# A fused relational-attention and graph-attention kernel: bias rows of 128, new engine orders, merged first loads, a split first projection, and the edge mask by ScalarE

## The chip, the cores and the metric

One Trainium2 chip, 8 cores. Each core computes 4 of the 32 graphs by itself, without exchange, and the metric is the device time in microseconds (us) of the slowest core. Lower is better.

## The reference

The input x is 32 graphs of 256 tokens with 128 features, and adj an integer 256x256 matrix for each graph (in the data only 0 and 1). Two layers follow one another.

Layer 0 (relational attention, 8 heads of 16): q = x Wq + bq, k = x Wk + bk; attn = softmax(q k^T / 4). For each relation code r of 4, v_r = x Wv[r] + bv[r], and the output sums (attn * (adj == r)) v_r. Then h = LN(x + out Wo + bo), and h = LN(h + gelu(h W1 + b1) W2 + b2).

Layer 1 (graph attention, two hops): twice, with W1 and then W2, Wh = h W; e = leaky_relu(Wh a_1 + (Wh a_2)^T); entries with adj <= 0 are set to -9e15; a softmax along the first token axis; h = att Wh. Then h = LN(residual + h), and h = LN(h + relu(h wf1 + b) wf2 + b).

## The kernel before, in words

Everything stays on chip between one load of the inputs and four stores of the results. All matmuls of floats are fp32, which the trace shows as two matmul records each. Every engine has its own instruction list, and the order in each list is written out in the code: `program(more)` of the tensor block and of the vector block (lines 599 and 799), the straight list at the end of the scalar block (lines 336 to 357) and the one of the gpsimd block (line 247). A wait on a semaphore stops all that is behind it in its engine's list. There is no planner at run time. One branch on the data (line 625) takes `program(False)` where adj holds only 0 and 1, as here.

The stages for one graph b, by the names in the code:

- `project(b)` (L373) makes q and k in one PSUM bank, and ScalarE's `keep_qk(b)` (L255, L258) adds the biases and writes q twice, once with the odd and once with the even heads scaled to zero, so that a matmul over a strip of 32 rows holds one head. `project(0)` waits for two loads (x of graph 0, w_early), `keep_qk(0)` for a third (cols), and `project(1)` to `project(3)` for one load of the other three graphs.
- `scores(b, c)` (L412): 8 score tiles of 256 columns, on strips of 32 rows of the array, four strips beside each other. VectorE's `reduce_max` (L646) takes the row maxima from PSUM. GpSimd's `split_max` (L211, L213) writes each maximum as a sum of two bf16 numbers, `turn_max` (L424) transposes these by four bf16 matmuls, and ScalarE's `max_copy` (L268) keeps the result.
- `scores_t(b, c)` (L437, L442): the transposed scores, again on strips of 32 rows, 512 columns a tile, with the negated maxima added by a bf16 matmul of ones. ScalarE's `exp_unit` (L275) and VectorE's `mask` (L664) follow.
- `values(b, q)` (L456): attention times values, on strips of 32 or 16 columns of the array.
- `attention_sum`, `turn`, `hidden`, `ff_sum`, `front_wh`, `front`, `back` use the whole 128x128 array. Where a sum begins, `go_around` (L496) puts the residual into PSUM by two transposes and then, three times for a graph, the bias by one bf16 matmul (L500) whose contraction has 3 rows: the fp32 bias as three bf16 parts, against ones. VectorE makes these parts in the first microseconds (L828 to L835).
- VectorE takes the layer norms' statistics (`statistics`, L734, L738), ScalarE the inverse deviation by Ln and Exp (`inverse_std`, L286, L289), VectorE the `norm` (L745).
- In layer 1, `edges_in` (L322) and `edges` (L780, L785) make the attention logits; `edges` adds `hidden_bias`, a bf16 mask of 0 or -2^53 for every pair of tokens, which GpSimd's `hide` (L224) makes once from adj. `exps` (L328), `weigh` (L796), `back` (L578, L584) follow.
- Gelu and Exp lie in different tables of ScalarE: `gelu_table()` and `exp_table()` (L305, L308) load them, four times each.
- `finish(b)` (L755, L761) is the last layer norm, in two passes of VectorE, and behind it SyncE stores the graph's result (L199).

The loads are all issued by SyncE, one behind the other (L183 to L196): x of graph 0, w_early, cols, the biases, x of graphs 1 to 3, adj, the value weights, their biases (spread over 128 partitions), late weights. Four to five microseconds of `keep_busy` (L364), 11 matmuls of ones, run on TensorE while the first loads are under way.

## Time and profile before

| what | us |
|---|---|
| median of 3 runs | 126.05 (125.99 to 126.28) |
| the profiled execution, its own time | 127.05 |
| its span on the slowest core, core 0 | 125.2 |
| spans of the other cores | 123.7 to 124.7 |
| TensorE busy | 110.7 |
| VectorE busy | 91.8 |
| ScalarE busy | 83.3 |
| GpSimd busy | 12.8 |

The span is the time from the first to the last instruction of a core, and 1.85 us of the execution lie outside it. A busy time is the union of an engine's instructions; matmuls are pipelined and their ends are modelled, so that a matmul's duration holds about 0.17 us after its last column and the time from start to start is the better measure. The chain of waits is followed back from the last instruction, at each step to what released it.

### The profile page before, as it was taken

How to read it: one execution, taken by the hardware profiler on the slowest of the kernel's cores; microseconds unless marked ns; L12 is line 12 of the kernel's file. 1: busy time of each engine (PE TensorE's matmuls, PEld its weight loads, DVE VectorE, ACT ScalarE, POOL GpSimd, SP SyncE). 2: the span in 40 equal slices, each digit the busy share in tenths (PEclk: the TensorE clock that was granted, in tenths of full speed). 3: DMA queues.
4: the chain of work that ended last, by engine and by line, in shares of the span. 5: the costliest groups of instructions: out<-in, count | busy, mean ns of one | idle time of the engine just before them, and what ended most of it. 6: DMA issues, size and time to landing. Idle time of an engine off the chain costs nothing.

```text
span 125.2 us, 2498 instructions; the slowest of 8 cores (123.7 to 125.2 us)
## 1 busy us (share of the span) xinstructions
PE 110.7 (88%) x948; PEld 78.1 (62%) x948; DVE 91.8 (73%) x250; ACT 83.3 (67%) x181; POOL 12.8 (10%) x24
## 2 busy tenths in 40 slices
PE   6929899989999999999999999894999899999910
PEld 6915654545554556446565789774866789898800
DVE  0484999899978995899989135855889689943470
ACT  4045931660668759967689999799888976765410
POOL 6000099900010001000000000000000000000000
PEclk9999999999999999999999999999999999999999
DMA  2997794000000000000000000000000000011011
GB/s 65 130 303 158 156 246 165 2 0 5 0 0 3 5 0 0 5 3 0 0 5 0 0 0 5 0 0 0 3 0 0 0 0 8 0 42 42 5 42 52
DMA packets 2453, 4.54 MB, mean 36 GB/s; under 512 B 387, under 2 KB 1798, under 8 KB 2310
## 3 DMA queue, kind: packets, MB, share of 16 engines
q1 hardware_dynamic: 2438, 4.34, 14.0%
q8 instruction: 9, 0.15, 0.6%
q14 instruction: 6, 0.05, 0.1%
HBM read 3.82 MB, written 0.52 MB: 35 GB/s over the span
## 4 chain that ended last, share of the span: by engine, by line
PE 63%; DVE 15%; ACT 10%; DMA 5%; issue 3%; SPq 1%; DVEq 0%
PE bank L456 9%; PE pair L533 7%; DVE row_max L646 7%; PE pair L546 6%; PE pair L437 6%; DMA x_t<-in_x_t 5%; PE pair L412 5%; PE bank L533 3%; DVE probs_one L664 3%; PE bank L546 3%; PE pair L514 3%; ACT hid L315 2%; PE pair L578 2%; PE pair L584 2%; PE pair L496 2%
## 5 line engine op out<-in xcount | busy, mean ns | idle before, releaser
L664 DVE SCALAR_TENSOR_TENSOR probs_one<-adj_in,probs 128x1024 f32<-128x1024 int32 x16 | 19.2, 1216 | 3.0 <-ACT probs L275 3.0
L646 DVE TENSOR_REDUCE row_max<-pair 128x4 f32<-128x1024 f32 x16 | 18.9, 1219 | 2.5 <-PE pair L412 2.4
L275 ACT ACTIVATE probs<-pair 128x1024 f32<-128x1024 f32 x16 | 16.0, 1022 | 6.5 <-PE pair L442 6.5
L546 PE MATMUL pair<-w_late,hid 128*128 128x128 f32 x96 | 13.0, 281 | 0.0
L533 PE MATMUL pair<-heads_qk,w_late 128*128 128x256 f32 x48 | 12.4, 384 | 0.4 <-ACT heads_qk L294 0.4
L546 PEld LDWEIGHTS pair<-w_late,hid 128*128 128x128 f32 x96 | 11.7, 191 | 0.9
L315 ACT ACTIVATE hid<-pair,cols 128x256 f32<-128x256 f32 x24 | 9.8, 473 | 3.0 <-PE pair L533 3.0
L456 PE MATMUL bank<-probs,v_base 128*32 128x256 f32 x128 | 10.2, 388 | 0.6 <-DVE v_one L638 0.5
L412 PE MATMUL pair<-heads_qk 32*128 32x256 f32 x128 | 9.2, 399 | 0.9 <-DVE row_max L646 0.7
L456 PE MATMUL bank<-probs_one,v_one 128*16 128x256 f32 x128 | 9.9, 379 | 0.0
L734 DVE BATCH_NORM_STATS2 stat<-pair 128x6 f32<-128x128 f32 x24 | 5.9, 289 | 4.9 <-PE pair L546 3.5
L533 PEld LDWEIGHTS pair<-heads_qk,w_late 128*128 128x128 f32 x48 | 8.3, 190 | 1.8 <-ACT heads_qk L294 1.1
L437 PE MATMUL pair<-heads_qk 32*128 32x512 f32 x64 | 9.1, 639 | 0.3 <-DVE row_max L646 0.3
L255 ACT ACTIVATE heads_qk<-bank,q_bias,cols 128x256 f32<-128x256 f32 x8 | 4.1, 562 | 7.3 <-PE bank L373 7.3
L412 PEld LDWEIGHTS pair<-heads_qk 32*128 32x128 f32 x128 | 5.9, 184 | 4.3 <-issue 3.0
L268 ACT COPY max_t<-pair 128x512 bf16<-128x512 bf16 x4 | 2.3, 584 | 9.2 <-PE pair L424 9.2
L328 ACT ACTIVATE v_base<-hid,neg_top 128x256 f32<-128x256 f32 x16 | 7.9, 499 | 0.5 <-DVE neg_top L785 0.5
L745 DVE TENSOR_SCALAR heads_qk<-pair,mean_var,inv_std 128x128 f32<-128x128 f32 x18 | 6.4, 404 | 1.8 <-ACT inv_std L289 1.8
L224 POOL TENSOR_SCALAR hidden_bias<-adj_in 128x2048 bf16<-128x2048 int32 x1 | 7.1, 7087 | 0.0
L780 DVE SCALAR_TENSOR_TENSOR hid<-hid 128x256 f32<-128x256 f32 x16 | 6.0, 416 | 1.2 <-ACT hid L322 1.2
L286 ACT ACTIVATE inv_std<-mean_var,eps 128x2 f32<-128x2 f32 x16 | 4.6, 290 | 3.0 <-DVE mean_var L738 2.9
L456 PEld LDWEIGHTS bank<-probs,v_base 128*32 128x32 f32 x128 | 2.9, 108 | 5.9 <-issue 4.0
(129 smaller groups left out, 211.8 us busy)
## 6 DMA issues: line engine op xcount, KB each, us to landing
adj_in<-in_adj_t SPq DMA_DIRECT2D x1, 1024.0 KB, 8.4
w_late<-in_w_late SPq DMA_DIRECT2D x1, 768.0 KB, 15.6
w_late<-in_w_late SPq DMA_DIRECT2D x1, 512.0 KB, 12.4
out_t<-result SPq DMA_DIRECT2D x4, 128.0 KB, 1.8
x_t<-in_x_t SPq DMA_DIRECT2D x1, 384.0 KB, 6.2
wv<-in_w_v SPq DMA_DIRECT2D x1, 256.0 KB, 9.8
bvb<-in_bv SPq DMA_DIRECT2D x2, 128.0 KB, 13.2
x_t<-in_x_t SPq DMA_DIRECT2D x1, 128.0 KB, 2.3
```

The source lines that it names most:

```text
L224: nc.gpsimd.tensor_scalar(hidden_bias[:].rearrange("p b c i -> p (b c i)"), adj_in[:].rearrange("p b c i -> p (b c i)"), 0.0, HIDDEN, ALU. ...
L275: nc.scalar.activation(probs[:, b % 2, q, :], pair[at % 3][:].rearrange("p g i -> p (g i)"), ACT.Exp).then_inc(exp_done, 1)
L315: nc.scalar.activation(hid[b][:, c, :], (X_BANK, Y_BANK)[half][b][:, at:at + N], (ACT.Gelu, ACT.Relu)[f], bias=cols[:, col:col + 1]).then_ ...
L328: last = nc.scalar.activation(att[b][:, c, :], edge[b][:, c, :], ACT.Exp, scale=-1.0, bias=neg_top[b][:, c:c + 1], accum_out=total[b][:, c ...
L412: last = nc.tensor.matmul(banks[g][:, N * j:N * j + N], heads_qk[b][two, j, 128 * c:128 * c + 128], heads_qk[b][two, 2, :], start=True, st ...
L437: nc.tensor.matmul(banks[g], heads_qk[b][two, 2, 128 * c:128 * c + 128], heads_qk[b][two, 0:2, :].rearrange("p j i -> p (j i)"), start=Tru ...
L456: last = nc.tensor.matmul(PV_BANK[32 * g:32 * g + m, N * grp:N * grp + N], w, rhs, start=group_start, stop=True, skip_group_check=True)
L533: last = nc.tensor.matmul((X_BANK, Y_BANK)[half][b][:, at:at + N], (w1, wf1)[f][:, 128 * c:128 * c + 128], ff_in[b], start=True, stop=True)
L546: last = nc.tensor.matmul(X_BANK[b][:, 128 * t:128 * t + 128], hid[b][:, c, 128 * t:128 * t + 128], (w2, wf2)[f][:, c, :], start=False, st ...
L646: nc.vector.tensor_reduce(row_max[:, b % 2, c, 2 * half:2 * half + 2, :].rearrange("p g j -> p (g j)"), pair[at % 3][:].rearrange("p g (j ...
L664: nc.vector.scalar_tensor_tensor(out=heads(probs_one[:, q, :]), in0=code, scalar=1.0, in1=src, op0=ALU.is_equal, op1=ALU.mult).then_inc(ma ...
L745: last = nc.vector.tensor_scalar(unit[b][:, c, :], token_sum(b, n, c), mean_var[b][:, c, 0:1], inv_std[b][:, c:c + 1], ALU.subtract, ALU.mult)
```

## The change

1. **Bias rows.** `bias_rows` has 128 partitions, of which 125 are zeros, and the bias matmul contracts over 128 rows of ones, not 3. The split into bf16 parts moves from VectorE to GpSimd, with three instructions a round in place of two; a memset of zeros is added.
2. **Orders.** The lists of TensorE, ScalarE and VectorE are written anew; they are described as orders that count passages between full and tiled matmuls. ScalarE's has three gelu tables in place of four.
3. **First loads.** x of graph 0, w_early and cols come in one load of 128 rows of 2,152 bytes. x of graph 1 comes by itself as the second load, the first two value weights and their (ready spread) biases as the third, then the biases, then x of graphs 2 and 3, adj, late weights, and the rest. `keep_busy` has 7 matmuls.
4. **First projection.** q and k of graph 0 go to two banks (`project_part`); ScalarE keeps q (`keep_q`), VectorE keeps k (`keep_k`).
5. **Row maxima.** The two heads of a strip share one set of 32 columns, so `turn_max` has two transposes, `max_copy` half the columns, and `scores_t` picks a head's maximum by a 0/1 matrix `sel`, in halves of 256 columns.
6. **Edge mask.** ScalarE takes the sign of adj - 0.5 (`take_signs`), VectorE's `hide` makes 0 or -2^53 of it, bf16 to bf16 in place.
7. **Last norm.** `finish` is cut into `centre` (no wait for the inverse deviation) and `finish`.

```
+                sp.dma_start(first[:], a["first"]).then_inc(first_in, 16)
+                sp.dma_start(x_rest[:, 0, :], a["x_t"][:, 0:N]).then_inc(x_in[0], 16)
+                sp.dma_start(v_weights[:, :, 0:2, :], a["v_first"]).then_inc(v_in, 16)
                 sp.dma_start(bias_rest[:].rearrange("p n d -> p (n d)"), a["biases"]).then_inc(biases_in, 16)
-                sp.dma_start(x_t[:, 1:B, :], a["x_t"][:, N:B * N].rearrange("d (b i) -> d b i", i=N)).then_inc(
-                    x_in[1], 16)
+                sp.dma_start(x_rest[:, 1:B - 1, :], a["x_t"][:, N:(B - 1) * N].rearrange(
+                    "d (b i) -> d b i", i=N)).then_inc(x_in[1], 16)
                 sp.dma_start(adj_in[:], a["adj_t"]).then_inc(adj_in_sem, 16)
...
+                def split_biases():
+                    pool.wait_ge(biases_in, 16)
+                    for k in range(2):
+                        nc.gpsimd.tensor_copy(bias_parts[:], bias_rest[:]).then_inc(bias_step, 1)
...
-                value_weights(); split_max(0); spread_a(); hide(); split_max(1); split_max(2); split_max(3)
+                value_weights(); split_biases(); split_max(0); split_max(1); spread_a(); split_max(2); split_max(3)
...
+                def take_signs():
+                    act.wait_ge(adj_in_sem, 16)
+                    nc.scalar.activation(hidden_bias[:].rearrange("p b c i -> p (b c i)"),
+                                         adj_in[:].rearrange("p b c i -> p (b c i)"), ACT.Sign,
+                                         bias=mhalf[:, 0:1]).then_inc(signs_ready, 1)
...
+                keep_q(); keep_qk(1); keep_qk(2); keep_qk(3); count_odd(); max_copy(0); exp_unit(0, 0); exp_unit(0, 1)
+                exp_unit(0, 2); take_signs(); exp_unit(0, 3); max_copy(1); exp_unit(1, 0); inverse_denominators(0)
...
+                inverse_std(1, 0); exp_unit(3, 2); keep_turned(1, 0); exp_unit(3, 3); gelu_table()
+                hidden_act(1, 0, 0); edges_in(0, 0); hidden_act(1, 0, 1); exp_table(); exps(0, 0)
+                inverse_denominators(3); inverse_std(2, 0); inverse_std(1, 1); second_input(0); keep_turned(2, 0)
+                inverse_std(3, 0); gelu_table(); hidden_act(2, 0, 0); keep_turned(1, 1); keep_turned(3, 0)
+                edges_in(0, 1); hidden_act(2, 0, 1); hidden_act(3, 0, 0); edges_in(1, 0); hidden_act(3, 0, 1)
+                exp_table(); exps(0, 1); inverse_std(2, 1); exps(1, 0); keep_turned(2, 1); inverse_std(0, 2)
...
                 def scores_t(b, c):
...
+                    for j in range(2):
+                        for g in range(4):
+                            two = slice(32 * g, 32 * g + 32)
+                            nc.tensor.matmul(banks[g][:, N * j:N * j + N], heads_qk[b][two, 2, 128 * c:128 * c + 128],
+                                             heads_qk[b][two, j, :], start=True, stop=False)
+                        for g in range(4):
+                            two = slice(32 * g, 32 * g + 32)
+                            last = nc.tensor.matmul(banks[g][:, N * j:N * j + N], sel[two, j, :], max_t[b][two, :],
+                                                    start=False, stop=True)
...
-                        nc.tensor.matmul(SUM_BANK[n][b][:, 0:N], ones_bf[0:3, :], bias_rows[:, BIAS[n]].rearrange(
+                        nc.tensor.matmul(SUM_BANK[n][b][:, 0:N], ones_bf[:], bias_rows[:, BIAS[n]].rearrange(
...
+                    values(1, 2, more); hidden(0, 0, 0); scores(3, 1); hidden(0, 0, 1); turn_max(2)
+                    values(1, 3, more); scores_t(2, 0); ff_sum(0, 0, 0); scores_t(2, 1); ff_sum(0, 0, 1); turn_max(3)
...
-                keep_busy(11)
-                project(0); project(1); scores(0, 0); project(2); scores(0, 1); project(3); scores(1, 0)
+                keep_busy(7)
+                project_part(0); project_part(1); project(1); scores(0, 0); project(2); scores(0, 1); project(3)
+                scores(1, 0); make_values(0); scores(1, 1); sum_odd(); turn_max(0); make_values(1); scores_t(0, 0)
...
+                def hide():
+                    dve.wait_ge(signs_ready, 1)
+                    flat = hidden_bias[:].rearrange("p b c i -> p (b c i)")
+                    nc.vector.tensor_scalar(flat, flat, -1.0, -HIDDEN / 2, ALU.add, ALU.mult).then_inc(hidden_ready, 1)
...
+                    statistics(0, 0); mask(1, 2); norm(0, 0); reduce_max(3, 0, 0); mask(1, 3); reduce_max(3, 0, 1)
+                    hide(); reduce_max(3, 1, 0); spread_denominators(1, more); reduce_max(3, 1, 1); mask(2, 0)
...
+                    statistics(0, 3); centre(0); statistics(1, 3); finish(0); centre(1); statistics(2, 3); finish(1)
+                    centre(2); finish(2); statistics(3, 3); centre(3); finish(3)
```

## Rows read from the trace of the kernel before

**Rows 1.** The page's slices: GB/s moved in each of 40 slices (3.13 us each).
```profile
GB/s 65 130 303 158 156 246 165 2 0 5 0 0 3 5 0 0 5 3 0 0 5 0 0 0 5 0 0 0 3 0 0 0 0 8 0 42 42 5 42 52
```

**Rows 2.** Busy time by stretch: from:to length, each engine's us (instructions), PE clock, DMA.
```profile
8.80:23.60 14.80, 13.64 (x110) 8.75 (x110) 11.77 (x16) 8.31 (x14) 8.12 (x7) 1.00 0.66 168
23.60:38.70 15.10, 14.12 (x172) 7.33 (x171) 14.19 (x20) 7.31 (x12) 2.15 (x5) 1.00 0.01 1
48.00:80.00 32.00, 31.91 (x304) 21.26 (x300) 22.71 (x58) 27.15 (x50) 0.00 (x0) 1.00 0.01 2
80.00:98.00 18.00, 14.96 (x87) 12.16 (x88) 13.98 (x64) 16.83 (x48) 0.00 (x0) 1.00 0.00 0
98.00:119.30 21.30, 21.30 (x149) 18.63 (x148) 14.68 (x64) 13.91 (x44) 0.00 (x0) 1.00 0.04 14
```

**Rows 3.** The chain of waits at the start: start us, duration us, what.
```profile
2.52 6.24 DMA x_t<-in_x_t
...
11.09 1.24 DVE row_max L646
...
13.58 1.24 DVE row_max L646
```

**Rows 4.** Timeline, TensorE's first instructions: start us, us, engine line op, tiles, count.
```profile
1.05 4.64 PE L364 MATMUL bank<-ones_w 128*128 128x128 f32 x22 [1.05 <-DVE ones_w L817]
```

**Rows 5.** The chain of waits around two sums of graph 3 and 1.
```profile
74.25 0.22 PE pair L496 x2
74.47 0.21 PE pair L500
74.68 1.09 PE pair L514 x8
75.77 0.89 PE pair L546 x8
```

**Rows 6.** One source line, the bias matmul: count, ns min/median/max, first and last start.
```profile
L500 PE MATMUL pair<-bias_rows,ones_bf x9: 277/278/278, 58.6 to 117.1; 3*128 3x256 bf16 x9
...
L500 PE MATMUL bank<-bias_rows,ones_bf x3: 277/277/278, 34.9 to 101.7; 3*128 3x256 bf16 x3
```

**Rows 7.** The chain of waits from 79 to 88 us: the table loads on it.
```profile
81.22 1.28 ACT L305
...
84.83 1.28 ACT L308
```

**Rows 8.** The chain of waits at 44 us: the transposes of the maxima.
```profile
44.49 0.33 PE pair L424 x4
```

**Rows 9.** Timeline: the last row maxima of graph 3, and `scores_t(2, 0)`.
```profile
44.56 2.35 DVE L646 TENSOR_REDUCE row_max<-pair 128x4 f32<-128x1024 f32 x2 [0.17 <-PE pair L412]
...
46.67 1.14 PE L437 MATMUL pair<-heads_qk 32*128 32x512 f32 x8
```

**Rows 10.** Groups by line and shape: busy us, mean ns of one, idle before.
```profile
L664 DVE SCALAR_TENSOR_TENSOR probs_one<-adj_in,probs 128x1024 f32<-128x1024 int32 x16 | 19.2, 1216 | 3.0 <-ACT probs L275 3.0
...
L224 POOL TENSOR_SCALAR hidden_bias<-adj_in 128x2048 bf16<-128x2048 int32 x1 | 7.1, 7087 | 0.0
...
L263 ACT ACTIVATE probs_one<-adj_in,mhalf 128x2048 f32<-128x2048 int32 x1 | 2.0, 2002 | 0.0
...
L828 DVE CAST bias_parts<-bias_rest 3x384 bf16<-3x384 f32 x2 | 0.6, 316 | 0.0
...
L219 POOL TENSOR_TENSOR wv<-wv 128x128 f32<-128x128 f32 x1 | 0.5, 454 | 12.6 <-DMA bvb<-in_bv 12.6
```

**Rows 11.** Timeline of the last graph's end.
```profile
117.28 2.05 PE L546 MATMUL pair<-w_late,hid 128*128 128x128 f32 x16
...
119.50 0.49 DVE L734 BATCH_NORM_STATS2 stat<-pair 128x6 f32<-128x128 f32 x2
120.02 0.25 DVE L738 BATCH_NORM_AGGREGATE mean_var<-stat 128x2 f32<-128x6 f32 x2
...
120.93 0.61 DVE L755 SCALAR_TENSOR_TENSOR heads_qk<-pair,mean_var,rows 128x128 f32<-128x128 f32 x2 [0.67 <-ACT inv_std L289]
```

More of the change, by code:

```diff
@@ L122, in build @@
         unit = [as_tokens(t[:, 2, :]) for t in heads_qk]
-        hop_first = [x_t[:, b, :] for b in range(B)]
+        hop_first = x_t
         att = [t[:].rearrange("p c h d -> p c (h d)") for t in v_base]
@@ L250, in _, with keep_q @@
                 act.preload_act_table_set("natural_log_exp_and_others")
+                def keep_q():
+                    act.wait_ge(first_mm, 1)
+                    for odd in range(2):
+                        last = nc.scalar.activation(heads_qk[0][:, odd, :], FIRST_BANK[0][:, 0:N], ACT.Identity,
+                                                    bias=q_bias[:, odd:odd + 1],
+                                                    scale=cols[:, COL_SCALE + odd:COL_SCALE + odd + 1])
+                    last.then_inc(first_qk, 1)
                 def keep_qk(b):
-                    act.wait_ge(proj_mm, b + 1)
+                    act.wait_ge(proj_mm, b)
                     for odd in range(2):
@@ L405, in scores @@
                 def scores(b, c):
-                    if c == 0:
-                        pe.wait_ge(qk_ready, b + 1)
+                    if b == 0 and c == 0:
+                        pe.wait_ge(first_qk, 2)
+                    elif c == 0:
+                        pe.wait_ge(qk_ready, b)
                     banks = banks_free("S", b, c)
@@ L432, in scores_t @@
                         if b == 0:
[L433 removed]
+                            pe.wait_ge(sel_ready, 1)
                     banks = banks_free("T", b, c)
[L435 to L443 removed]
+                    for j in range(2):
[7 more added lines that the diff above has]
+                                                    start=False, stop=True)
                     last.then_inc(st_mm, 1)
@@ L599, in program @@
                 def program(more):
-                    make_values(3); scores_t(0, 1); more_values(more); values(0, 0, more); values(0, 1, more)
-                    scores(2, 0); values(0, 2, more); values(0, 3, more); scores(2, 1); turn_max(1); prepare()
-                    scores_t(1, 0); attention_sum(0); scores_t(1, 1); values(1, 0, more); scores(3, 0); turn(0, 0)
-                    values(1, 1, more); hidden(0, 0, 0); values(1, 2, more); scores(3, 1); turn_max(2)
-                    hidden(0, 0, 1); values(1, 3, more); scores_t(2, 0); ff_sum(0, 0, 0); ff_sum(0, 0, 1)
@@ L605, in program @@
-                    scores_t(2, 1); turn_max(3); values(2, 0, more); values(2, 1, more); scores_t(3, 0); turn(0, 1)
-                    values(2, 2, more); values(2, 3, more); front_wh(0, 0); attention_sum(1); front(0, 0)
-                    scores_t(3, 1); values(3, 0, more); values(3, 1, more); attention_sum(2); turn(1, 0)
-                    values(3, 2, more); hidden(1, 0, 0); values(3, 3, more); turn(2, 0); hidden(1, 0, 1); back(0, 0)
-                    hidden(2, 0, 0); ff_sum(1, 0, 0); hidden(2, 0, 1); front_wh(0, 1); attention_sum(3)
@@ L622, in _ @@
-                make_values(0); scores(1, 1); sum_odd(); turn_max(0); make_values(1); scores_t(0, 0); make_values(2)
+                    scores(2, 0); more_values(more); values(0, 0, more); values(0, 1, more); scores(2, 1)
+                    values(0, 2, more); turn_max(1); values(0, 3, more); scores_t(1, 0); prepare(); scores_t(1, 1)
+                    attention_sum(0); values(1, 0, more); scores(3, 0); values(1, 1, more); turn(0, 0)
+                    values(1, 2, more); hidden(0, 0, 0); scores(3, 1); hidden(0, 0, 1); turn_max(2)
@@ new lines, in program @@
+                    values(1, 3, more); scores_t(2, 0); ff_sum(0, 0, 0); scores_t(2, 1); ff_sum(0, 0, 1); turn_max(3)
+                    values(2, 0, more); scores_t(3, 0); values(2, 1, more); values(2, 2, more); values(2, 3, more)
+                    turn(0, 1); attention_sum(1); front_wh(0, 0); scores_t(3, 1); values(3, 0, more); turn(1, 0)
+                    attention_sum(2); hidden(1, 0, 0); front(0, 0); hidden(1, 0, 1); values(3, 1, more)
+                    values(3, 2, more); values(3, 3, more); ff_sum(1, 0, 0); ff_sum(1, 0, 1); back(0, 0)
@@ L864 @@
     scale = np.stack([even, 1 - even]) * np.float32(DH ** -0.5)
+    part_row = np.arange(D) % 32
+    pick = np.stack([(part_row == j) | (part_row == 2 + j) for j in range(2)]).astype(np.float32)
     take = np.zeros((2, D), np.float32)
```

264 lines of the change are left out of this document (127 added, 137 removed).

## The prediction, made before the result was known

> **What bounds the kernel now.** I read the busy times by stretch first, then the chain of waits, then the timeline where the two disagree. The reader is to see a different bound in each stretch. Until 13 us the chain runs over a load: x of graphs 1 to 3 lands at 8.77 us, the first `reduce_max` starts at 11.09 and the third, the first of the next score unit, at 13.58 [rows 3]. From there to about 38 us VectorE leads, 14.19 of 15.1 us busy at the end of that stretch. From 48 to 80 us TensorE leads with 31.91 of 32 us. From 80 to 98 us ScalarE leads, 16.83 of 18, and TensorE stands idle for 3.04 us. From 98 to 119.3 us TensorE is full again [rows 2]. Then comes a tail of VectorE and ScalarE on the last graph [rows 11]. I therefore price each edit by the stretch it falls into.
>
> The sum below is made against the profiled execution, 127.05 us with a span of 125.2; the median shown, 126.05, lies 1.00 lower. That core's start was the latest of the eight, so I take the same gain off the median.
>
> **The change part by part.**
>
> *First loads and first projection.* The order of work makes `scores(0, 1)` wait for the x of graphs 2 and 3, which is now the fifth load as before, but with more ahead of it: 269 + 128 + 256 + 4.5 + 256 = 914 KB up to its end, against 128 + 128 + 12 + 4.5 + 384 = 657. At 303 and 130 GB/s, the slices in which the old load ran [rows 1], the 257 KB cost 0.85 to 2.0 us. I take 1.2, so it lands at about 9.97. From landing to the first reduction the chain took 11.09 - 8.77 = 2.32 us for a projection and a score unit [rows 3]; the third reduction then starts at 12.3, against 13.58: a gain of 1.3. The first two reductions no longer need that load, and must be ready earlier: the merged load should land at about 4.2; the 14 warm-up records end at 1.05 + 14 x 0.20 = 3.9, as 22 took until 5.5 [rows 4]; four projection records at the warm-up's pace, each twice as wide, last 1.7; q on ScalarE and k on VectorE go beside each other, then a score unit, so that the first reduction starts near 8 and the third, 2.49 later [rows 3], is free from 10.5. The load decides. Bounds: the gain is 2.49 minus the delay of the load, hence 0.5 at 130 GB/s and 2.5 with no delay; I would not put it below 0. What follows moves along one to one, as VectorE has no reserve there [rows 2].
>
> *Bias rows.* In the chain a bias takes 0.21 us itself, and the eight matmul records behind it 1.09, where eight records behind full matmuls take 0.89 [rows 5]: 0.41 in all. With 128 rows it is a full matmul of 256 bf16 columns. An fp32 record of 128 columns takes 0.89 / 8 = 0.11 [rows 5], four of them 0.44, while four bf16 records of 128 columns take 0.33 with a passage among them [rows 8]; so the new bias takes 0.22 at most, at the fp32 pace, and 0.11 at half the cost a column, which I take. That leaves 0.30 for each (0.19 at the other end). There are 12 [rows 6]. The first, at 34.9, is under VectorE's lead, and one more falls into ScalarE's stretch; ten count: 3.0 us. Ends: 1.9 for ten at 0.19, 3.6 for all twelve at 0.30. The split moves to GpSimd: two multiplications of 384 elements at 384 / 2048 of 7.09 us each, two additions between 0.45 and 1.36 and four copies that I bound by the same [rows 10], 5.4 to 10.8 us in all. They stand in GpSimd's list in front of `split_max(0)`, which has its input at about 14.7; behind it wait `turn_max(0)` and the first exponentials. From about 8 us the split ends between 13.4 and 18.8: nothing to some 3 us late for TensorE, which does `scores(1, 1)` until about 17 in any case. I take nothing and keep 2 us for the upper end.
>
> *Orders of TensorE.* In both lists as written I counted each step from one kind of matmul to another (32-row strips for the scores, narrow column strips for the values, the whole array for the rest): 44 before, 44 after. The 24 passages into and out of the bias go away by the rows, not by the order. So the order itself is worth 0 in passages.
>
> *Tables.* ScalarE's list has three gelu tables for four: two loads of 1.28 us fewer, and the two on the chain at 81.2 and 84.8 [rows 7] stand in just the stretch where TensorE idles 3.04 us [rows 2]. The gain is between 0 (the new order makes other waits) and 2.6; I take 2.0. `take_signs` adds 2.0 us to ScalarE (`count_odd` is the same pass over the same 2,048 integers [rows 10]) between two exponentials at about 26 us, where ScalarE is busy for 7.31 of 15.1 us [rows 2]; the exponential behind it is needed two masks and a reduction later. Nothing, and 1 us if that cover is gone.
>
> *Maxima.* Two transposes of four go: half of 0.33 minus its passage, 0.1 each, for the two in TensorE's stretch 0.2 [rows 8]. The halves of `scores_t` stream the same columns.
>
> *Edge mask.* GpSimd's 7.09 us [rows 10] were beside everything. VectorE now has one more pass, in front of the reduction for which `scores_t(2, 0)` waits. That reduction ended 45.7, `scores_t(2, 0)` began at 46.67 [rows 9], so 0.9 us are free. No row shows a bf16 pass of this size. From above: the mask's 1,024 elements take 1.216, twice that is 2.4. From below: the cast of 384 elements in 0.316 [rows 10], which has a fixed part, gives 1.0 for 2,048 if half of it is fixed. I take 1.3, the end nearer by kind of operation, hence a loss of 0.4 (0 to 1.5). The Trainium skill (VectorE: DVE Perf Modes, section "The perf-mode tier table") gives 693 ns for a scalar operation over 2,048 bf16 elements in SBUF; by that the pass would fit into the free 0.9 us and the sum would be 0.4 better.
>
> *Tail.* The last `centre`, 0.61 us, now runs beside Ln and Exp, which take from 120.3 to 120.9 [rows 11]: 0.6. The one before no longer holds VectorE until 119.50, where TensorE ended at 119.33: 0.2. Together 0.8 (0.5 to 0.9).
>
> Sum: 1.3 + 3.0 + 2.0 + 0.2 + 0.8 - 0.4 = 6.9 us. 127.05 - 6.9 = 120.15 for a profiled run, **119.15** for the median.
>
> **The rivals.**
>
> *The other engines take over.* TensorE gets shorter in 48 to 98 us, but ScalarE, 27.15 of 32 us and then 16.83 of 18, is close behind [rows 2], and the new lists may set new waits. Then only the biases from 48 to 70 us and after 98 count, seven at 0.30, with start and tail: 2.1 + 1.3 + 0.8 - 0.4 = 3.8, or 122.25. For it: ScalarE's share. Against it: two table loads less are just what ScalarE needs.
>
> *The start brings nothing.* The load of graphs 2 and 3 lands 2.5 us later, as all value weights for codes 0 and 1 go first. Then 5.6 remain: 120.5. The slices show 130 GB/s at the lowest, which speaks for 2.0 at most. The Trainium skill (DMA: Bandwidth & Descriptors, section "Specifications") has transfers under 512 bytes below line rate; the merged load takes away 128 rows of 96 bytes, which no run here shows by itself, and by it the load would come earlier than I put it.
>
> *Everything falls into place.* TensorE's idle 3.04 us go entirely and the load is not late: 1.0 + 1.2 more, 116.9.
>
> *Slower: TensorE stays at the lower clock.* The first records run 0.20 us apart for 128 columns, twice the 0.11 of later [rows 4, 5], that is 1.2 in place of 2.4 GHz, and the pace changed at about 5 us after four microseconds without a pause. With four matmuls fewer, TensorE may stand idle before the first load lands, and stay at 1.2 GHz while it only works in pieces. From 8.8 to 23.6 us TensorE is busy for 13.64 us [rows 2]; if 8 of these are columns under way, they take 8 more at half the pace and eat all of the gain: 127.2. It decides from some 13 us at the lower clock on. Against it: TensorE waited for the load until 8.77, and then a projection and a score unit took 2.32 us, no more than the 2.49 between the later reductions [rows 3].
>
> *The change doesn't do what it says:* the passages of the orders, 44 and 44, see above; the forecast already has it at zero.
>
> **How the numbers follow.** The forecast, 0.57, with 117.8 to 120.5 as its own range; other engines take over 0.22; no gain at the start 0.10; everything falls into place 0.06; lower clock 0.05. The range takes the first and third, half of the last but one and the better part of the second: 116.9 to 122.8. About 0.2% is what this measurement can tell from no change, 125.8 to 126.3. Only the slow clock, and the far end of the second rival, reach there: faster 0.93, same 0.02, slower 0.05.
>
> **What would show it.** Right: the first reduction near 8 us and the third near 12.3; 0.11 us for a bias in the chain, and eight records behind it in 0.89; six table loads in place of eight, and less than 1.5 us idle TensorE in the stretch before the last feed-forwards; `centre` beside Ln. Wrong: a third reduction at 13 or later; the pass of `hide` above 2 us with TensorE waiting at `scores_t(2, 0)`; TensorE idle for more than 3 us between the last `values` and the last `back`; records 0.2 us apart beyond 8 us. The time is wrong above all if the new lists make ScalarE or VectorE late where TensorE led.

## The result, and the profile after

The changed kernel takes 120.84 us (median of four runs, 120.36 to 121.14) against 126.05: the ratio is 0.958 (95% interval 0.953 to 0.962), 5.2 us less where 6.9 were forecast. Its profiled execution took 120.65 us with a span of 118.9, so against the profiled execution of before (127.05, 125.2) it is 6.4 us shorter. In some executions of the runs below one die worked at a lower clock; these are left out of every comparison.

Five marks can be found in every trace of this kernel: the start of the third `reduce_max`, the end of the last `values`, of the last `back` of the second hop, of the last `ff_sum`, and of the last `finish`. The stretches between them carry the whole comparison. They answer to [rows 2], cut anew, so the slowest core of before stands here first (from:to length, then each engine's busy us and instructions, TensorE's granted clock, DMA share, GB/s):

```profile
core 0: us, PE busy (x) PEld busy (x) DVE busy (x) ACT busy (x) POOL busy (x), PEclk, DMA share, GB/s
13.58:68.46 54.88, 52.94 (x571) 29.41 (x572) 49.12 (x82) 36.07 (x59) 10.80 (x13) 1.00 0.12 33
68.46:108.21 39.75, 36.65 (x237) 31.10 (x238) 28.11 (x121) 35.37 (x95) 0.00 (x0) 1.00 0.01 1
108.21:119.33 11.12, 11.12 (x77) 9.56 (x75) 5.74 (x25) 5.83 (x17) 0.00 (x0) 1.00 0.07 25
119.33:125.20 5.87, 0.00 (x1) 0.00 (x0) 2.12 (x9) 0.50 (x2) 0.00 (x0) 0.95 0.16 50
```

and the slowest core of after:

```profile
11.17:65.63 54.46, 52.23 (x663) 33.96 (x664) 47.72 (x74) 37.58 (x57) 4.75 (x14) 1.00 0.11 31
65.63:103.59 37.96, 36.50 (x245) 31.69 (x245) 28.57 (x124) 31.80 (x94) 0.00 (x0) 1.00 0.01 1
103.59:112.70 9.11, 9.11 (x66) 8.30 (x64) 6.78 (x30) 6.03 (x18) 0.00 (x0) 1.00 0.09 31
112.70:118.90 6.20, 0.00 (x0) 0.00 (x0) 1.97 (x8) 0.50 (x2) 0.00 (x0) 0.79 0.15 48
```

The third reduction starts 2.41 us earlier. Up to the last values almost nothing is gained (0.42). Behind them TensorE's stretches are 3.80 us shorter: 2.16 in busy time and 1.64 in idle time (3.10 idle before, 1.46 after). The new lists also moved work across the marks, and so a single stretch of before and after is not the same work: the first holds one `hidden` more (four records of 256 columns, some 0.86 us), and one feed-forward sum (11 records with its bias, some 1.4 us) left the third for the second. The tail from the last `ff_sum` on, which has lost part of its work, is 0.33 us longer.

The start, as chain of waits, answers to [rows 3] (start us, us, what):

```profile
1.05 3.36 PE bank L397 x14
4.41 0.85 PE bank L403 x2
5.27 0.85 PE pair L403 x2
6.12 1.42 PE bank L413 x4
7.54 1.12 PE pair L454 x16
8.65 0.02 issue
8.68 1.24 DVE row_max L693
...
11.17 1.24 DVE row_max L693
```

No load stands in it. The x of graphs 2 and 3 landed at 7.30 us on this core; it is TensorE that is late. That is so on cores 1, 2 and 3. On cores 0, 4, 5 and 7 TensorE still waits 0.40 to 1.15 us for that load, and the third reduction starts 2.32 us behind its landing, just the 2.32 of [rows 3]. On core 5 (start us, us, what ended the wait):

```profile
8.57 0.70 PE L413 MATMUL bank<-x_rest,first 128*128 128x256 f32 x2 [1.15 <-DMA x_rest<-in_x_t]
```

The chain around a sum of graph 2, behind 106 us, answers to [rows 5]:

```profile
106.67 0.28 PE pair L536 x2
106.96 0.11 PE pair L540
107.07 0.89 PE pair L588 x8
```

The bias (L540) takes 0.11 for 0.21, and the eight records behind it 0.89 for 1.09. The table loads answer to [rows 7], on a chain on which ScalarE has most of the time from 60 to 81 us:

```profile
64.67 1.28 ACT L341
...
71.79 1.28 ACT L338
...
78.50 1.28 ACT L341
```

The tail answers to [rows 11] (start us, us, engine line operation, what ended its wait):

```profile
113.27 0.25 DVE L790 BATCH_NORM_AGGREGATE mean_var<-stat 128x2 f32<-128x6 f32 x2
113.55 0.30 ACT L319 ACTIVATE inv_std<-mean_var,eps 128x2 f32<-128x2 f32 x1 [1.67 <-DVE mean_var L790]
113.55 0.61 DVE L807 SCALAR_TENSOR_TENSOR heads_qk<-pair,mean_var,rows 128x128 f32<-128x128 f32 x2
113.88 0.20 ACT L322 ACTIVATE inv_std<-inv_std 128x2 f32<-128x2 f32 x1
114.19 0.62 DVE L816 SCALAR_TENSOR_TENSOR result<-heads_qk,inv_std,rows 128x128 f32<-128x128 f32 x2
```

`centre` (L807) runs beside Ln and Exp, as forecast. VectorE is done at 114.81, and the span ends at 118.86: 4.05 us, where it was 2.99.

### The profile page after: what moved, and what is told of

The parts are those of the page before. It is cut to its first block, busy times and chain, and to the rows that moved or that the text cites. A ratio compares the mean times of both kernels' runs of the same rounds, so it can differ in the third digit from the quotient of the medians.

```text
span 118.9 us, 2659 instructions; the slowest of 8 cores (117.3 to 118.9 us)
## 1 busy us (share of the span) xinstructions
PE 107.7 (91%) x1028; PEld 81.7 (69%) x1028; DVE 89.7 (75%) x246; ACT 81.0 (68%) x179; POOL 11.7 (10%) x32
## 4 chain that ended last, share of the span: by engine, by line
PE 60%; ACT 19%; DVE 13%; issue 3%; DVEq 0%
PE bank L496 9%; PE pair L478 6%; PE pair L454 6%; DVE row_max L693 5%; PE pair L588 5%; ACT hid L348 4%; PE pair L575 4%; PE bank L588 3%; PE bank L397 3%; PE bank L575 3%; ACT v_base L361 3%; ACT probs L308 3%; ACT hid L355 3%; PE pair L620 3%; DVE probs_one L711 3%
## 5 line engine op out<-in xcount | busy, mean ns | idle before, releaser
L588 PE MATMUL pair<-w_late,hid 128*128 128x128 f32 x96 | 12.0, 275 | 0.0
L348 ACT ACTIVATE hid<-pair,first 128x256 f32<-128x256 f32 x24 | 10.1, 488 | 1.8 <-PE pair L575 1.8
L454 PE MATMUL pair<-heads_qk 32*128 32x256 f32 x128 | 9.2, 399 | 1.6 <-DVE row_max L693 1.4
L478 PE MATMUL pair<-heads_qk 32*128 32x256 f32 x128 | 10.1, 400 | 0.4 <-ACT probs L308 0.2
L496 PE MATMUL bank<-probs,v_base 128*32 128x256 f32 x128 | 10.1, 387 | 0.0
L454 PEld LDWEIGHTS pair<-heads_qk 32*128 32x128 f32 x128 | 6.0, 184 | 4.7 <-issue 2.4
L478 PEld LDWEIGHTS pair<-heads_qk 32*128 32x128 f32 x128 | 5.3, 184 | 3.4 <-issue 2.0
L840 DVE CUSTOM_DVE_ANT_0 hid<-hid,hidden_bias 128x256 f32<-128x256 f32 x16 | 6.1, 420 | 0.0
L301 ACT COPY max_t<-pair 128x256 bf16<-128x256 bf16 x4 | 1.5, 372 | 6.5 <-PE pair L465 6.5
L496 PEld LDWEIGHTS bank<-probs_one,v_one 128*16 128x16 f32 x128 | 3.9, 97 | 2.8
```

The costliest lines, as they stand in the source:

```text
L348: nc.scalar.activation(hid[b][:, c, :], (X_BANK, Y_BANK)[half][b][:, at:at + N], (ACT.Gelu, ACT.Relu)[f], bias=cols[:, col:col + 1]).then_ ...
L454: last = nc.tensor.matmul(banks[g][:, N * j:N * j + N], heads_qk[b][two, j, 128 * c:128 * c + 128], heads_qk[b][two, 2, :], start=True, st ...
L478: nc.tensor.matmul(banks[g][:, N * j:N * j + N], heads_qk[b][two, 2, 128 * c:128 * c + 128], heads_qk[b][two, j, :], start=True, stop=False)
L496: last = nc.tensor.matmul(PV_BANK[32 * g:32 * g + m, N * grp:N * grp + N], w, rhs, start=group_start, stop=True, skip_group_check=True)
L588: last = nc.tensor.matmul(X_BANK[b][:, 128 * t:128 * t + 128], hid[b][:, c, 128 * t:128 * t + 128], (w2, wf2)[f][:, c, :], start=False, st ...
```

## The experiments

All stretches in one table: median of the eight cores (for `a_noelse` of cores 0 to 5), us. TensorE's three stretches are the same within 0.1 us on nearly all cores of a kernel, but for the first one of `a_inline`, `a_hidepool` and `b_orders` (57.1 to 60.0, 58.9 to 60.4, 55.76 to 56.54). Kernels with `a_` are the changed one with an edit, with `b_` the one before.

| kernel | to third reduction | to last values | to last back | to last ff_sum | to last finish | to the end | ratio to before (95%) |
|---|---|---|---|---|---|---|---|
| before | 12.72 | 54.88 | 39.75 | 11.13 | 2.86 | 2.77 | 1 |
| after | 10.59 | 54.47 | 37.98 | 9.11 | 2.11 | 3.97 | 0.958 (0.953 to 0.962) |
| `a_bias3` | 10.63 | 55.45 | 38.65 | 9.70 | 2.11 | 3.66 | 0.970 (0.968 to 0.973) |
| `b_bias128` | 12.58 | 53.88 | 39.12 | 10.24 | 3.16 | 2.61 | 0.985 (0.979 to 0.991) |
| `b_orders` | 12.37 | 55.89 | 38.67 | 9.71 | 2.97 | 2.75 | 0.989 (0.985 to 0.993) |
| `a_tables` | 10.67 | 54.47 | 40.83 | 9.11 | 2.11 | 3.60 | 0.979 (0.975 to 0.982) |
| `a_noelse` | 10.45 | 54.47 | 37.99 | 9.11 | 2.11 | 2.55 | 0.945 (0.942 to 0.948), two runs |
| `a_pad4` | 10.99 | 54.47 | 37.98 | 9.11 | 2.11 | 2.65 | 0.955 (0.953 to 0.957) |
| `a_xfirst` | 10.85 | 54.47 | 37.97 | 9.11 | 2.11 | 3.90 | (120.8 us in two runs) |
| `a_warm4` | 11.71 | 54.47 | 37.97 | 9.11 | 2.11 | 3.61 | 0.965 (0.962 to 0.968) |
| `a_inline` | 10.67 | 57.92 | 37.99 | 9.11 | 2.11 | 2.51 | 0.978 (0.973 to 0.984) |
| `a_hidepool` | 10.66 | 60.01 | 37.97 | 9.11 | 2.11 | 3.55 | 0.998 (0.996 to 1.000) |
| `a_merge` | 10.21 | 54.47 | 48.10 | 9.11 | 2.11 | 4.01 | 1.041 (1.036 to 1.046) |
| `a_wait` | 10.94 | 54.47 | 37.99 | 9.11 | 2.11 | 2.69 | 0.945 (0.942 to 0.948) |

**Bias on 3 rows again (`a_bias3`), and the 128 rows alone (`b_bias128`).**

```
-  ones_bf[:], bias_rows[:, BIAS[n]]               # a_bias3
+  ones_bf[0:3, :], bias_rows[0:3, BIAS[n]]
-  bias_rows = sb("bias_rows", [3, 3, NC, D], BF16)   # b_bias128, with the matmul over 128 rows
+  bias_rows = sb("bias_rows", [128, 3, NC, D], BF16)
+  nc.gpsimd.memset(bias_rows, 0.0)
   ...                                                # the waits for the zeros
```

> The changed kernel with the bias matmul back on 3 rows; all else as changed. Theory A (the forecast's step: a 3-row bias costs 0.30 us more on TensorE, 0.10 in its own record, 0.10 in the pass of x ahead of it and 0.10 in the eight records behind it, and TensorE leads in all stretches that hold one): 12 x 0.30 = 3.6 us, less one or two that fall beside idle TensorE, so 123.9 to 124.5 us against 120.84, a ratio to the kernel before of 0.982 to 0.987. Theory B (ScalarE has taken over behind 60 us): seven biases count, 2.1 us or less, a ratio of 0.975 or lower.

> The kernel before with bias rows of 128 and zeros as the only edit; the split of the biases stays on VectorE, the zeros are written by GpSimd at the start. Theory A (0.30 us for each of ten biases): 126.05 - 3.0 = 123.05, ratio 0.976 (0.971 to 0.981). Theory B (VectorE leads at the first, ScalarE in 80 to 98 us, so that only the biases from 48 to 70 us and behind 98 count): 2.1 us, ratio 0.983 or higher.

The bias rows are worth 2.24 us in the changed kernel (0.98 + 0.67 + 0.59 in the three TensorE stretches) and 2.22 in the one before (1.00 + 0.63 + 0.89, less 0.30 that the tail gives back). Both ratios fall to theory B, but that of `b_bias128` alone would not decide: in two of the three compared runs (125.0 and 125.1 us) a core lost time to a lower clock (its mean granted clock is 0.971), in the third (124.04) none did. In its trace this is core 3, at a granted clock of 0.50 from 85.4 to 88.8 us, with 40.71 us where the others have 39.1. So the stretches decide. Theory A had the price right at the place, though: set record by record against `a_bias3`, the pass of x ahead takes 0.218 us for 0.314, the bias 0.109 for 0.208, the eight records behind 0.893 for 0.995. That is 0.30 each. What failed is how many count. In the changed kernel the two biases behind the last `back` gave 0.59, the four up to the last values 0.98, but the six between gave 0.67 of 1.8:

```profile
66.62:105.28 38.66, 37.50 (x244) 31.27 (x245) 28.54 (x124) 31.45 (x94) 0.00 (x0) 1.00 0.01 1
```

This is that stretch of `a_bias3`. Against the changed kernel's, TensorE is busy 1.00 us longer and idle 0.30 less (1.16 for 1.46). So part of the saved time turned into waits, in the stretch where ScalarE has most of the chain. These 0.30 are seen; the other 0.8 of the 1.8 stand in longer steps between records, which the busy time does not tell from work, and what made them longer stays open.

**The new lists alone (`b_orders`), and two more table loads (`a_tables`).** `b_orders` is the kernel before with the three lists of the changed one, without `hide`, `take_signs` and `centre`.

```
   inverse_std(3, 0); gelu_table(); hidden_act(2, 0, 0);          # a_tables
+  exp_table();
   keep_turned(1, 1); keep_turned(3, 0); edges_in(0, 1);
+  gelu_table();
   hidden_act(2, 0, 1)
```

> The kernel before with the new lists of TensorE, VectorE and ScalarE behind the start (six table loads for eight, other orders), and none of the other edits: bias on 3 rows, loads and projections as before, edge mask on GpSimd, the last norm in one piece. Theory A (the forecast: orders 0, tables 2.0): 124.05, ratio 0.984 (0.981 to 0.988). Theory B (the orders pay too, since idle TensorE fell from 5.04 to 3.69 us between the third reduction and the last feed-forward, and the lists were also made for shorter biases): anything from no gain (ratio 0.997 to 1.003), if the lists fit only the other edits, to 1.4 us (ratio 0.989).

> The changed kernel with one more pair of table loads (exp and gelu) between the two gelu of graph 2 in the first feed-forwards, 2 x 1.28 us of ScalarE at about 73 us. Theory A (ScalarE is on the chain of waits from 60 to 81 us, so the two loads of the kernel before were worth about 2 us): 2.0 to 2.6 us longer, 122.8 to 123.4 us, ratio 0.974 to 0.979. Theory B (TensorE still leads and the loads hide beside it): under 0.6 us, ratio 0.963 or lower.

The lists alone are worth 1.4 us, theory B's far end. They make the stretch to the last values 1.01 longer, and the next two 1.08 and 1.42 shorter, but most of the first and all of the third are the `hidden` and the sum that changed stretch. Over the three together TensorE's busy time stays within 0.1 us (100.6 before, 100.7) and its idle time falls by 1.6 (5.1 to 3.5). A pair of table loads costs 2.85 us in its stretch, 2.6 in the time: all of its own 2.57 is on the path, as theory A had it. If the two loads that went were worth as much, the rest of the reordering cost some 1.2 us, in waits. That is an estimate from two kernels; no run takes the loads away without the new order.

**The last store (`a_noelse`, `a_pad4`).** SyncE issues the four stores within 6.8 us (13.6 before), and the last took 3.6 us to land on core 3. The trace points at a cause. DMA from 114.9 to 118.8 us, in 40 slices of 0.1 us; then queues by kind (packets, MB, share) and the store's us to landing:

```profile
GB/s 0 0 0 84 0 0 0 42 242 294 347 221 105 11 168 0 0 0 0 0 0 0 0 0 11 11 11 95 11 11 21 0 0 0 0 0 0 0 0 0
q1 hardware_dynamic: 144, 0.13, 10.3%
q14 instruction: 2, 0.02, 1.5%
q8 instruction: 1, 0.02, 1.4%
out_t<-result SPq DMA_DIRECT2D x1, 128.0 KB, 3.6
```

Nearly all of the store has gone by 116.3 us, then a thin rest follows after a gap. Its packets one by one (start us + ns; the unmarked ones are the store's rows of 1 KB, `s` its 16 completions):

```
116.16+46 116.16+9s 116.17+47 116.19+9s 116.20+9s 116.21+46 116.25+9s 116.36+904[q8 16384B]
117.25+124 117.36+138 117.48+107 117.57+121 117.58+436[q14 8192B] 117.68+121 117.79+89 117.87+46 117.92+46 117.96+9s
```

120 of 128 rows are through by 116.26; the other eight, the share of one DMA engine of 16, come behind a read of 16 KB of instructions. Such a read starts at 115.0 to 116.4 us on all cores, with eight packets behind it on seven of them. On core 2 it came just after the store's packets, and there the end took 2.53 us.

```
-  with pe.Else():                  # a_noelse
-      program(True)
       program(False)               # a_pad4
+      pe.wait_ge(finished, 1)
+      keep_busy(4)
```

> The changed kernel whose TensorE program holds only the list for two codes (the list for more codes is left out on TensorE, so nothing has to be jumped over at its end). Theory A (the last store waits behind a read of 16 KB of TensorE's instructions, which the trace shows at 115.0 to 116.4 us, on one of the DMA engines): that read is gone, the last store lands 1.8 us behind its issue on every core as the first two do, and the stretch from the last finish to the end falls from 3.97 us (median of the cores) to 2.2 to 2.8; 1.2 us less, about 119.6, ratio 0.949. Theory B (the four stores have come closer together and crowd each other): the stretch stays near 4 us and the ratio at 0.958.

> The changed kernel with eight more records (four fp32 matmuls of 128 columns, 0.86 us) at the end of TensorE's list, behind its last real work. Theory A (a read of TensorE's instructions holds up the last store): the read moves from 115.0 to 116.4 us to 115.9 to 117.3, mostly behind the last store's packets (114.7 to 116.2 us); the stretch from the last finish to the end falls from 3.97 to 2.6 to 3.2 us, 0.8 to 1.3 us less in all, ratio 0.948 to 0.952. Theory B (crowded stores): no change, ratio 0.958.

Without the far jump at the end of TensorE's list the read is gone, and the time falls by a further 1.3%. The same view of core 5, from 114.7 to 117.3 us:

```profile
GB/s 0 0 0 0 0 0 0 126 0 0 0 0 0 79 236 284 378 331 268 221 110 63 16 32 0 0 0 0 0 0 0 0 0 0 0 0 0 0 0 0
q1 hardware_dynamic: 144, 0.13, 15.0%
q14 instruction: 1, 0.01, 1.2%
out_t<-result SPq DMA_DIRECT2D x1, 128.0 KB, 2.0
```

So theory A holds, and crowded stores (theory B) are out: here they lie as close together, and the end takes 2.55 us. `a_pad4` was meant to push the read 0.9 us back, behind the store, and moved the first read by only some 0.15 us against the end of the last `ff_sum`: the extra records did not hold it back, and why is not shown. Five cores went free (2.45 to 2.65 us), three did not (4.10 to 4.30), and the time barely moved.

**The start (`a_xfirst`, `a_warm4`).**

```
-  sp.dma_start(v_weights[:, :, 0:2, :], ...)     # a_xfirst: now behind the load of x_rest[:, 1:B - 1]
-  keep_busy(7)                                   # a_warm4
+  keep_busy(4)
```

> The changed kernel with the load of x of graphs 2 and 3 issued ahead of the first value weights. Theory A (the forecast's step: that load decides when the third reduction starts): it lands about 0.8 us earlier and the third reduction with it on every core, 0.8 us less, ratio 0.951. Theory B (on the cores whose first projection runs at the lower pace, third reduction at 10.85 to 11.17 us, the projections decide, and the slowest core is one of these): the cores at 10.16 to 10.34 us start up to 0.5 us earlier, the others not, and the time stays within 0.3 us, ratio 0.955 to 0.960.

> The changed kernel with four warm-up matmuls (8 records) for seven (14 records, until 4.2 us, while the merged load lands at 3.5 to 4.1). Theory A (TensorE comes to its higher pace some time after its first work, whatever that is): the first projection starts 0.1 to 0.6 us earlier, the third reduction up to 0.5 us, 0.2 to 0.5 us less, ratio 0.954 to 0.956. Theory B (TensorE has to work without a pause to come to the higher pace): it pauses 0.4 to 1.0 us ahead of the load, the records of 256 columns stay at 0.43 us each for longer, and the third reduction starts 0.5 to 2 us later, ratio 0.962 to 0.974.

With `a_xfirst` the x of graphs 2 and 3 landed at 5.6 to 7.7 us for 7.1 to 8.5, and only core 4 still waits for it, 0.22 us. The third reduction did not come earlier (10.85 for 10.59), since TensorE's pace took the load's place. The first projection on core 3 and on core 0 of the changed kernel (ns min/median/max, first and last start):

```profile
L403 PE MATMUL bank<-first x2: 634/634/634, 4.2 to 4.6; 128*128 128x256 f32 x2
...
L403 PE MATMUL bank<-first x2: 379/380/381, 4.2 to 4.4; 128*128 128x256 f32 x2
```

The records start 0.43 us apart on the one and 0.22 on the other, behind the same 14 warm-up records. By this pace the one is at 1.2 and the other at 2.4 GHz; the trace's first entry for the granted clock comes where the pace has risen, at 7.11 us on core 3 and 4.09 on core 0. In the changed kernel the pace rises at 6.7 to 7.1 us on cores 1, 2 and 3, which have their third reduction at 10.97 to 11.17 us, and at 4.1 to 5.1 on the others. Of these, cores 0, 4 and 7 wait for the load and have it at 10.16 to 10.34, core 6 waits for nothing (10.19), and core 5 has the latest load (8.53) and the third reduction at 10.85. So two things set the start, and in this execution the pace set it on the slowest core. In the execution of `a_xfirst` the pace rose late, at 5.8 to 7.2 us, on seven cores of eight; so the run shows that the earlier load doesn't help there, and not what it is worth on cores that begin fast. The time stays, as theory B of that run had it, but not core by core.

In `a_warm4` TensorE pauses 0.6 to 1.5 us ahead of the first load; its pace rises at 5.2 to 10.6 us, and the third reduction starts 1.12 us later: theory B of that run.

**The edge mask (`a_hidepool`).**

```
+  hide()                              # GpSimd, between spread_a() and split_max(2)
-  take_signs()                        # ScalarE
-  hide()                              # VectorE
```

> The changed kernel with the edge mask back on GpSimd (one pass over the integers behind the second split of maxima, 7.1 us), no sign on ScalarE and no pass on VectorE. Theory A (the forecast: VectorE's pass makes the reduction behind it late for scores_t of graph 2): the stretch from the third reduction to the last values gets 0.4 us shorter than its 54.47 us. Theory B (the pass takes 0.69 us in the trace after, less than the 0.9 us that were free ahead of scores_t of graph 2): that stretch stays within 0.1 us, ratio 0.958 as the changed kernel, unless GpSimd's longer list makes the maxima of graph 2 late.

Neither theory: 5.5 us longer. The timeline of its slowest core (start us, us):

```profile
19.73 7.09 POOL L244 TENSOR_SCALAR hidden_bias<-adj_in 128x2048 bf16<-128x2048 int32 x1
...
20.28 5.03 DVE L717 SCALAR_TENSOR_TENSOR probs_one<-adj_in,probs 128x1024 f32<-128x1024 int32 x1 [0.90 <-ACT probs L314]
...
27.87 0.66 PE L502 MATMUL bank<-probs,v_base 128*32 128x256 f32 x4 [3.84 <-DVE v_one L691]
```

VectorE's mask, which reads two tensors from SBUF, takes 5.03 us where all its likes take 1.22, and TensorE waits 3.84 us. After that wait its granted clock is 0.50, 1.2 GHz, for 3.4 to 6.8 us, on every core:

```profile
27.80:31.40 3.60, 3.53 (x32) 1.48 (x32) 3.60 (x4) 0.00 (x0) 0.00 (x0) 0.50 0.02 5
```

The Trainium skill (SBUF — State Buffer, section "Who interferes with whom") has a VectorE instruction with two SBUF inputs contend with a GpSimd instruction that reads SBUF; the trace agrees, 5.03 against 1.22 us. But the overlap alone does not cost it: here the mask ends 1.5 us ahead of the pass's shown end, and in `b_orders`, which has the new order and the pass in its old place, the first mask begins 1.0 us ahead of the shown end and is not longer:

```profile
16.65 7.09 POOL L224 TENSOR_SCALAR hidden_bias<-adj_in 128x2048 bf16<-128x2048 int32 x1
...
22.73 1.22 DVE L664 SCALAR_TENSOR_TENSOR probs_one<-adj_in,probs 128x1024 f32<-128x1024 int32 x1 [0.93 <-ACT probs L275]
```

How far into the pass the two get in each other's way is not settled; GpSimd's shown ends are rough.

**One list with small jumps (`a_inline`), two tables less (`a_merge`).** `a_inline` puts the work for more codes into five blocks within one TensorE list; `a_merge` puts the gelu of graph 1 behind one table load with those of graphs 2 and 3.

> The changed kernel in which TensorE no longer has two whole lists behind one branch, but one list with the work for more codes in five small blocks that are jumped over (one ahead of the values, one in the last values of each graph); what it computes is the same. Theory A (a jump over a small block costs TensorE little, since its queue of matmuls goes on meanwhile): the far jump and the read of 16 KB at the end are gone, the stretch from the last finish to the end is 2.55 us, the other stretches grow by under 0.3 us, ratio 0.945 to 0.948. Theory B (each jump costs a read of instructions, 1 us and more as on VectorE's jump at the end, which leads to its next instruction 2.8 us later): the five jumps add 2 to 10 us between the first values and the last, ratio 0.965 or higher.

> The changed kernel with one pair of table loads fewer (two gelu tables for three): the gelu of graph 1 waits for those of graphs 2 and 3, and TensorE's and VectorE's lists are put after it (first feed-forward sum of graph 1 behind the attention sum of graph 3, its graph stage later). Theory A (ScalarE is on the chain from 60 to 81 us, where a pair of loads more cost 2.6 us): up to 2.0 us less, stretch from the last values to the last feed-forward 45.1 us for 47.1, ratio 0.942 to 0.950. Theory B (what graph 1 does later comes back as waits of TensorE behind 66 us): no gain or a loss, that stretch 47 to 49 us, ratio 0.958 to 0.972.

Both lose. In `a_inline` four of the five jumps cost nothing, and one, in the last values of graph 0, holds TensorE for 2.55 us with nothing to wait for (timeline of core 3):

```profile
29.08 0.64 PE L496 MATMUL bank<-probs,v_base 128*32 128x256 f32 x8
32.27 0.62 PE L496 MATMUL bank<-probs_one,v_one 128*16 128x256 f32 x8 [2.55 <-issue]
```

Theory B for that one jump, theory A for the others and for the end (2.51 us). Behind that stall the granted clock is 0.50 for 3.4 to 6.8 us on cores 0, 1, 4 and 5; these take 58.5 to 60.0 us to the last values, the others 57.1 to 57.3. `a_merge` loses 10.1 us in one stretch: a late graph 1 brings more waits of TensorE than the loads were worth, and behind them 3.4 us at a granted clock of 0.50 on every core.

**A version that beats both (`a_wait`).**

```
       program(False)
+      pe.wait_ge(stat_done[3], B)
   with pe.Else():
```

> The changed kernel with one wait more: at the end of its list, and before it jumps over the list for more codes, TensorE waits until VectorE has taken the statistics of the last graph (about 1.6 us ahead of the end of the last finish; its last matmul ended 0.5 us before that). Everything is computed as before. Theory A (the reads of TensorE's instructions follow its jump, the second of them 3 to 4 us behind the first): the first read moves from 2.4 us ahead of the end of the last finish to about 0.6 us ahead, the second from 0.8 to 1.7 us behind it to 2.5 us behind or later, so that the last store's packets (0.8 to 1.4 us behind it) meet neither; the stretch from the last finish to the end falls from 3.97 to 2.5 to 2.8 us, ratio 0.945 to 0.949. Theory B (the reads don't hang on the jump, or TensorE's own end becomes the last): the stretch stays at 3.5 us or more, ratio 0.955 or higher.

It holds: the second read now starts 2.7 to 3.3 us behind the last `finish`, on no core ahead of the store, whose end takes 2.53 to 2.85 us. DMA of its slowest core from 115.75 us to 119.2, in 40 slices:

```profile
GB/s 0 0 0 0 95 0 0 0 47 226 273 368 309 167 83 24 12 12 0 0 0 0 0 0 0 0 0 0 0 0 190 0 0 95 0 0 0 0 0 0
out_t<-result SPq DMA_DIRECT2D x1, 128.0 KB, 2.1
```

The store is whole, and the read (190 in the later slices) comes behind it. The ratio is 0.945 (0.942 to 0.948), about 119.2 us if the kernel before takes 126.05.

## Why the forecast held, and where it missed

The forecast's sign held, and each of its larger terms stayed within its bounds; of its sum of 6.9 us, the stretches give 5.9. That the sum came so near is partly luck: start and edge mask brought 0.8 and 0.6 us more than put, bias rows and tables 0.8 and 0.6 less, and with the tail these terms add up to 7.0. What is missing is a loss at the end that no term held. The measured 120.84 us lies just outside the forecast's own 117.8 to 120.5 and inside the whole range; it is nearest to the 120.5 of "the start brings nothing", though the start brought more than forecast. Term by term:

- **Start, 1.3: measured 2.1** (2.4 on the slowest cores). The step that failed is the delay of 1.2 us. The load landed no later than before, 7.1 to 8.5 us against 6.55 to 8.77. "The load decides", with 2.32 us from landing to the third reduction, held on four cores; on cores 1, 2 and 3 TensorE's lower pace decided, with the third reduction at 10.97 to 11.17 us. The Trainium skill's sentence in that part, by which the load would come earlier than put, points the right way, but no run separates the short rows from the rest.
- **Bias rows, 3.0: measured 2.2.** Right in the price of 0.30 each, wrong in how many count in full: the forecast left out the first and one of ScalarE's stretch, but in the new order six stand between the last values and the last `back`, and these gave 0.67 us in all. The bounds, 1.9 to 3.6, held it.
- **Tables and orders, 2.0: measured 1.4** (`b_orders`). By `a_tables` two loads are worth more than put, 2.6. By that the step that failed is "the order itself is worth 0", judged by passages alone: TensorE's busy time indeed stayed the same, but the order cost about 1.2 in waits (the estimate above).
- **Maxima 0.2 and edge mask −0.4: together +0.4** (`a_bias3` against `b_orders`, 55.45 against 55.89, with the projections and the split of the biases in it; `b_orders` differs from core to core, so 0.3 to 1.1). VectorE's pass took 0.690 us, not 1.3, and no record of `scores_t` waited for VectorE. The Trainium skill's 693 ns (VectorE: DVE Perf Modes, section "The perf-mode tier table") was the better figure than the estimate from a cast of 384 elements.

```profile
L718 DVE TENSOR_SCALAR hidden_bias<-hidden_bias x1: 690/690/690, 42.1 to 42.1; 128x2048 bf16<-128x2048 bf16 x1
```

- **The edge mask's old place.** "GpSimd's 7.09 us were beside everything" holds for the kernel before, where the first mask starts at 23.64, 0.7 us ahead of the pass's shown end, and takes 1.21. It holds in the new order too, as long as the pass stays right behind the first split (`b_orders`, 1.22). Only where `a_hidepool` puts it, behind the second split, does it meet the first mask soon after its own start (0.6 us on the slowest core), for 5.5 us in all. The old place in the changed kernel itself, where GpSimd splits the biases first, was not run: the first split ends at 14.43 us there, and with `spread_a` (0.52) and 7.09 the pass would last until 22.0 (an estimate from these rows), while the first mask starts at 20.65. The overlap would be 1.4 us, and 1.0 is what `b_orders` shows to be free.
- **Split of the biases on GpSimd, 0: right.** It ran from 7.1 to 13.9 us, within the bounds, and `turn_max(0)` waited 0.3 us for a reduction.
- **Tail, 0.8: measured 0.86** (2.97 to 2.11, `b_orders` against after).
- **What lies behind the last `finish`, taken as unchanged: measured 1.2 longer.** The largest miss, and in no rival. Neither the store nor the reads of instructions had a row in the argument. Before, the second read began 0.4 us ahead to 0.3 behind the last `finish`, early enough to hold up the store little; after, it began 0.7 to 1.7 us behind it, where the store's packets are. The shorter tail alone brings the last `finish` 0.75 us nearer to TensorE's end (2.86 to 2.11), so a part of the tail's gain was lost again here.
- **From the profiled run to the median.** Between the profiled executions the gain is 6.4 us, between the medians 5.2. "The same gain off the median" cost these 1.2 us: the profiled run of before had one late core and lay 1.0 above its median, that of after lay 0.2 below its own.

Of the rivals, "the other engines take over" named the right place and mechanism, but it took only part of the gain. The lower clock was there, through most of the first projections on three of the eight cores, and cost these some 0.8 us at the start, not 8. `a_warm4` shows how near it is: six records less, and a sixth of the gain is lost. "Everything falls into place" foresaw the load that isn't late; its idle TensorE stayed, 1.46 us.

## What to carry to other kernels

Price a saving on one engine stretch by stretch, and count only where that engine leads after the change, too: the same 0.30 us was worth 0.30, 0.25 or 0.11. An instruction that was hidden beside its neighbours is hidden only as long as the same kinds of instructions run beside it: look up what will do so in the new order. Before you compare two orders stretch by stretch, count the records in each: work that moved across a mark looks like a gain on one side and a loss on the other. Look past the last instruction: where a program holds a second list that it jumps over, the reads that the jump sets off can hold up the last store, and here a wait ahead of the jump brought 1.3%.

## What the runs showed of the hardware

- A read of 16 KB of instructions goes over the same DMA engines as the kernel's own transfers. In the changed kernel it took 0.9 to 1.6 us, and on seven cores eight packets of the store came behind it; behind the last `finish` the median core took 3.97 us, and 2.55 without the read. The Trainium skill (DMA: Bandwidth & Descriptors, section "Queues, rings and completion order") has each engine take turns between its queues packet by packet, a whole packet at a time; the trace fits in that one packet of 16,384 bytes goes through whole ahead of eight of 1,024. It doesn't show why on core 3 none of these eight went between 115.6 and 116.36 us, when the others did and the read is not yet shown.
- TensorE's reads follow its jump: with `a_wait` the first moved from 0.2 us ahead of the last `ff_sum`'s end to 1.4 to 2.1 behind it, and the second stayed 3 to 4 us behind the first.
- With the same instructions from 1.05 us on, the cores of the changed kernel came to the higher pace at 4.1 to 7.1 us, and at 5.2 to 10.6 where TensorE had paused 0.6 to 1.5 us ahead of the first load (`a_warm4`).
- A matmul over 3 rows of the array between matmuls over 128 costs 0.10 us three times: in the record ahead, in its own, and in the first behind it (0.314, 0.208 and 0.995 us against 0.218, 0.109 and 0.893 for the two, one and eight records).
